# Causal attention of an eight-core transformer kernel: the last two periods in another order, with four score banks instead of two

**Trace summary.** One profiled execution on the slowest core, in us unless ns is written; L12 is line 12 of the kernel. 1 busy time (PEld: TensorE's weight loads), 2 busy tenths in 40 slices (PEclk: granted clock), 3 DMA queues, 4 the chain that ended last, 5 costly groups with the idle time before them and its releaser, 6 DMA issues. The chain is left out here.

```text
span 267.8 us, 4902 instructions; the slowest of 8 cores (266.9 to 267.8 us)
## 1 busy us (share of the span) xinstructions
PE 251.0 (94%) x1700; PEld 189.4 (71%) x1700; DVE 176.6 (66%) x424; ACT 145.1 (54%) x271; POOL 131.4 (49%) x193
## 2 busy tenths in 40 slices
PE   7988889798999999999889999999999999799995
PEld 5646556556556678778556776789989884599994
DVE  1477763767126799999795686779858562582563
ACT  4540545535574565356515757756656566578900
POOL 9538968688901199940080387459857400100000
PEclk9999999999999999999999999999999999999999
DMA  6793313220200404000014500000000000000000
GB/s 127 179 238 114 96 64 103 95 81 12 78 0 0 149 11 154 22 2 1 0 39 151 186 0 0 4 2 0 0 5 0 2 0 2 0 2 0 1 0 22
DMA packets 6456, 13.03 MB, mean 49 GB/s; under 512 B 1696, under 2 KB 4000, under 8 KB 6304
## 3 DMA queue, kind: packets, MB, share of 16 engines
q1 hardware_dynamic: 6432, 12.72, 16.2%
HBM read 12.59 MB, written 0.13 MB: 47 GB/s over the span
## 5 line engine op out<-in xcount | busy, mean ns | idle before, releaser
L638 ACT ACTIVATE cau_pT<-ps 128x512 f32<-128x512 f32 (+1 forms) x48 | 24.4, 530 | 28.5 <-PE ps L537 28.1
L1214 DVE CUSTOM_DVE_ANT_0 ps<-ps,rel_diag 128x512 f32<-128x512 f32 x32 | 22.3, 700 | 15.5 <-PE ps L937 14.1
L698 DVE TENSOR_REDUCE cau_negmax<-ps 128x2 f32<-128x256 f32 (+3 forms) x32 | 25.6, 821 | 8.9 <-PE ps L513 8.7
L1118 ACT ACTIVATE rel_probs<-ps,rel_negmax 128x512 f32<-128x512 f32 x32 | 22.0, 691 | 11.7 <-DVE rel_negmax L1214 11.2
L67 PE MATMUL ps<-idle 128*128 128x256 bf16 x163 | 24.7, 291 | 2.7 <-DVE ln_modulated L368 1.2
L1123 ACT COPY rel_pT<-ps 128x512 f32<-128x512 f32 x31 | 18.1, 584 | 11.8 <-PE ps L1018 11.8
L1509 PE MATMUL ps<-h_hi,up_hi 128*128 128x512 f32 (+1 forms) x68 | 24.0, 354 | 0.0
L1911 POOL TENSOR_TENSOR up_lo<-raw,up_hi 128x512 fp32r<-128x512 f32 (+1 forms) x18 | 22.9, 1273 | 1.4
L1510 PE MATMUL ps<-h_lo,up_hi 128*128 128x512 f32 (+1 forms) x68 | 23.1, 340 | 0.0
L1511 PE MATMUL ps<-h_hi,up_lo 128*128 128x512 f32 (+1 forms) x68 | 23.1, 339 | 0.0
L67 PEld LDWEIGHTS ps<-idle 128*128 128x128 bf16 x163 | 16.5, 106 | 7.2 <-DVE ln_modulated L368 1.8
(11 more groups left out here) (311 smaller groups left out, 668.2 us busy)
## 6 DMA issues: line engine op xcount, KB each, us to landing
raw<-in_up SPq DMA_DIRECT2D x8, 512.0 KB, 4.7
down<-in_down SPq DMA_DIRECT2D x1, 2176.0 KB, 10.3
raw<-in_down SPq DMA_DIRECT2D x2, 512.0 KB, 3.8
const_own<-in_own SPq DMA_DIRECT2D x1, 522.0 KB, 5.5
wqk<-in_wqk SPq DMA_DIRECT2D x1, 512.0 KB, 5.9
raw<-in_pe SPq DMA_DIRECT2D x1, 512.0 KB, 3.7
raw<-in_wp SPq DMA_DIRECT2D x1, 512.0 KB, 4.6
wqk<-in_wqk SPq DMA_DIRECT2D x1, 384.0 KB, 5.0
```

Source lines behind the costliest of these rows:

```text
L638: act.activation(pT[:, (g * HG + h) % NPT, kind * T:kind * T + w], exp_bank(n)[:, 0:w], ACT.Exp, scale=SCALE).then_inc(exp_ready, 1)
L698: ve.tensor_reduce(negmax[:, i, col:col + QW + 1:QW], ps[:, first:first + 2, 0:(i + 1) * P], AX_X, ALU.max, negate=True).then_inc(max_read ...
L1118: act.activation(probs[:, n % 2, i, :], S(i), ACT.Exp, bias=negmax[:, n, i:i + 1], scale=-1.0).then_inc(exp_ready, 1)
L1214: ve.tensor_tensor_reduce(S(i), S(i), diag_of(n, i), -1.0, -NEG, ALU.add, ALU.min, negmax[:, n, i:i + 1]).then_inc(max_ready, 1)
```

**Old kernel.**

- median of 3 runs: 269.78 us
- the profiled execution's own time: 269.65 us
- its span, slowest core (core 3): 267.8 us
- spans of the 8 cores: 266.9 to 267.8 us
- granted TensorE clock, mean of each core: 0.999 to 1.000 of 2.4 GHz
- TensorE busy: 94% of the span
- VectorE, ScalarE, GpSimd busy: 66%, 54%, 49%
- period 3 and the values of group 3: about 66.7 to 79.0 us of the span
- end of the block: about 81.5 us

**Computes.**

```python
q = (x @ Wq).reshape(b, t, h, d) * scale
k = (x @ Wk).reshape(b, t, h, d) * scale
v = (x @ Wv).reshape(b, t, h, d)
dot = jnp.einsum('bqhd,bkhd->bhqk', q, k)
dot = jnp.where(causal[None, None], dot, -jnp.inf)
attn = jax.nn.softmax(dot, axis=-1)
out = jnp.einsum('bhqk,bkhd->bqhd', attn, v).reshape(b, t, h * d)
return out @ Wo
x = x + ga * attention(h)
```

**Modification.** In periods 0 to 2 nothing stands in another place except the gates' preparation, which leaves period 2. In period 3, which gets a function of its own (`last_scores`), the values of group 2 are cut in four and put among the key scores: part 0 before unit 0, part 1 after unit 1, part 3 after unit 2, part 2 after unit 3. The gates are spread after unit 5, the sums of group 2 come after unit 6, and part 0 of group 3's values after unit 10. Period 4 (`end`) has parts 1, 3 and 2, four idle products (six before, and they now stand ahead of the sums), the sums and behind them `turn_x`. The key scores of group 3 use four banks in turn, 4, 5, 0 and 3, so that unit u waits for the exponential of u - 4. ACT copies group 2's output after its exponential of unit 4 (after unit 2 before), and in period 4 loads the square root's table after its copy of group 3's output (before it until now). DVE does spread_gates, select and scale_weights in this order right behind add_maxima of period 3.

```diff
@@ -448,7 +448,8 @@
         score_banks = lambda s: (0, 1) if s % 2 == 0 else (2, 3)
-        exp_bank = lambda u: ps[:, 4 + u % 2, :]
+        LAST = (NG - 1) * NST
+        exp_bank = lambda n: ps[:, 4 + n % 2, :] if n < LAST else ps[:, (4, 5, 0, 3)[(n - LAST) % 4], :]
@@ -516,8 +517,6 @@
                 pe.wait_ge(k_stacked, min(g + 2, NG))
-                if g == NG - 1:
-                    pe.wait_ge(output.gated_ready, 1)
@@ -528,7 +527,10 @@
-                wait_past(pe, exp_ready, g * NST + u - 1)
+                if g < NG - 1 or u < 2:
+                    wait_past(pe, exp_ready, g * NST + u - 1)
+                elif u >= 4:
+                    pe.wait_ge(exp_ready, LAST + u - 3)
@@ -580,7 +578,36 @@
+            def last_scores(g):
+                turn_maxima(g)
+                values(g - 1, 0)
+                for u in range(NST):
+                    key_scores(g, u)
+                    if u == 1:
+                        values(g - 1, 1)
+                    elif u == 2:
+                        values(g - 1, 3)
+                    elif u == 3:
+                        values(g - 1, 2)
+                    elif u == 5:
+                        spread_gates()
+                    elif u == 6:
+                        sums(g - 1)
+                    elif u == 10:
+                        values(g, 0)
+
+            def end(g):
+                values(g, 1)
+                values(g, 3)
+                values(g, 2)
+                keep_clock(pe, k, ps[:, 0, :], 4)
+                sums(g)
+                turn_x()
+
             def body(p):
+                if p >= NG - 1:
+                    last_scores(p) if p < NG else end(p - 1)
+                    return
@@ -602,18 +629,13 @@
                         elif u == 4:
-                            if p == NG:
-                                turn_x()
                             sums(p - 1)
-                            idle_products(p, 6)
-                    if p == NG - 2 and u == 3:
-                        spread_gates()
@@ -655,12 +677,10 @@
-                if p == NG:
-                    load_table(act, k, ACT.Sqrt)
-                    if u == 2 and tail:
+                    if u == (4 if p == NG - 1 else 2) and tail:
                         copy_out(p - 1)
@@ -668,6 +688,8 @@
+                if p == NG:
+                    load_table(act, k, ACT.Sqrt)
@@ -736,16 +758,14 @@
-                if p == NG - 2:
+                if p == NG - 1:
                     ve.wait_ge(*start["flags"])
                     spread_gates()
-                if p == NG:
                     selection.select(ve)
+                    scale_weights()
                 for s in range(NS):
-                    if p == NG - 2 and s == 5:
-                        scale_weights()
```

More of the change, by code:

```diff
@@ L565, in turn_x @@
                     pe.matmul(TOK[t], xP[:, t * P:(t + 1) * P], k["ident"], start=True, stop=False, skip_group_check=True)
-            def idle_products(p, count):
-                if p == NG:
-                    keep_clock(pe, k, ps[:, 0, :], count)
             def before():
```

**After the run.** About level: a run takes 0.42% less time than it did.

The changed kernel took 268.55 us (median of 10 runs; the kernel before 269.65 us in its 10): a ratio of 0.9958 with a 95% interval of 0.9948 to 0.9968, or 1.1 us less.

What follows compares the result with a forecast made beforehand. TensorE and ACT were taken to wait in turn over two PSUM banks in the last periods of causal attention. 0.30 + 0.76 + 0 = 1.06 us off 269.65 gave 268.6 us, range 267.8 to 269.4.

Steps and rivals of the forecast that it cites:

- Period 2, 0.30: With the gates' product gone from period 2, the sums start 0.30 us earlier and the turned maxima follow by as much.
- Waits, 1.94: From group 2's values to the end of group 3's: 11.83 us less 9.89 of TensorE work, 1.94 of waits all gone.
- Gates' product, at most 0.30: Moved into period 3, the product costs TensorE at most 0.30 us there, what it was worth in period 2.
- Cuts, 0.26 each: Each extra place in period 3 where key scores split the values costs 0.26 us; three cost 0.78.
- Period 3 as a whole, 0.76: Saving in period 3: 1.94 of waits less 0.30 for gates, 0.78 for cuts and 0.10 for the copy, 0.76 us.
- Order worth nothing by itself: In period 3, the order of TensorE's pieces gains 0 us so long as none waits.
- The block's end, nothing: From the last copy to the next block, moving x and the table load wins or loses nothing: 0.07 won, 0.17 lost.
- the first (waits change place): Rival, chance 0.17: TensorE waits at other points of period 3, half the 1.94 stays, 0.09 us gained, 269.5 us.
- The second (cuts are hidden): Rival, chance 0.12: cutting the values in period 3 costs nothing, 0.78 us more gained, 267.8 us.
- the main rival of the experiments: In period 3, values among the scores, starting exponentials early, are what removes the waits; four banks alone at most 0.4 us faster.
- The third: Rival, chance 0.05: ACT's table load decides the block's end; paid once more, ACT comes 1.04 us after TensorE, 269.6 us.
- The fourth: Rival, chance 0.04: TensorE's clock falls to 1.2 GHz in the next block, 5.97 us more, 274.6 us.

Runs made afterwards that it cites:

- e3_gates_back: Changed kernel with the gates' product and DVE's two gate steps back in period 2, select staying in period 3; 268.39 to 268.95 us with all cores at full clock.
- e1_banks_only: Kernel before with only the four banks for period 3's key scores and their wait for unit u - 4, all orders kept; 267.98 us, ratio 0.9938.
- e6_group2_whole: Changed kernel with group 2's values in one piece before unit 0, ACT's copy before its first exponential, sums after unit 1; 267.50 us, ratio 0.9920.
- e7_both_whole: Changed kernel with group 2's values whole before unit 0 and group 3's values all together behind unit 11; 267.47 us, ratio 0.9921.
- e2_two_banks: Changed kernel with its new order but two banks again and the wait for the exponential of u - 2; 269.02 us, ratio 0.9978.
- e9_whole_two_banks: Changed kernel with both groups' values whole, but two banks and the wait for the exponential of u - 2; ratio 0.9991 (0.9931 to 1.0051).
- e8_x_split: Changed kernel with both groups' values whole, plus two tiles of x turned ahead of group 3's sums replacing idle products, two behind; ratio 0.9854 (0.9757 to 0.995).

**Why the prediction was right.**

The forecast was 268.6 us from a sum of 1.06 us; measured are 268.55 us and 1.1 us, by distances 1.14. The mechanism was right: waits of two banks go, TensorE's own work is left, and cuts cost. That the sum came so near is in part luck, since two terms were mis-sized in opposite directions. Its terms:

- **Period 2, 0.30: measured 0.26.** Shown by `e3_gates_back`, which takes 0.25 of it back. The sums did start when the copy let them, and the shift reached the maxima nearly whole.
- **Waits, 1.94: mis-sized, they were about 2.25.** This is the step that failed most. `e1_banks_only` has the old order: the values of group 3 end 74.78 + 2.36 - 66.89 = 10.25 behind the start of group 2's, where it was 11.83, and 0.67 of that is a new wait, so 11.83 - 10.25 + 0.67 = 2.25 us of waiting went. The ledger called 9.89 us work, and it was 9.58. Its slots were read in a trace in which TensorE was being held up, and some of that was in them: the sums, taken as 0.50, are 72.38 - 71.97 = 0.41 without waits, and units of the three kinds, taken as 0.38, 0.43 and 0.28, are 0.36, 0.41 and 0.25 (72.99 - 72.63, 73.76 - 73.35, 72.63 - 72.38).
- **Gates' product, at most 0.30: it takes 0.43.** What it was worth in period 2 was no bound, since there the copy became late next. With the wait for the copy (0.10 forecast, 0.08 measured) it makes 0.51 instead of 0.40. And the two are not independent: without the product the wait grows to 0.51 (`e3_gates_back`).
- **Cuts, 0.26 each: measured 0.27 to 0.29** (`e6_group2_whole`, `e7_both_whole`). The Trainium skill (TensorEngine Tiling (Array Packing), Key Properties) says that changing the tiling mode drains TensorE. The traces agree in that each change costs time; a drain as such they don't show. Without the three cuts and the copy's wait the kernel is 0.9 us faster.
- **Period 3 as a whole, 0.76: measured 0.90.** By the measured terms it is 2.25 - 0.51 - 3 x 0.27 = 0.93.
- **Order worth nothing by itself: right with four banks,** shown by unit 0, which may start at 1.00 or 2.29 without harm. With two banks it isn't so: the new order is 0.34 us shorter although the product is in it (`e2_two_banks`), and 0.37 shorter than the order of `e9_whole_two_banks`.
- **The block's end, nothing: measured 0.02 lost.** TensorE arrives at 2.19 where I had up to 2.31; ACT at 2.10 (2.07 forecast), DVE at 1.98 (1.94).
- **DVE in period 3, nothing: right,** though the queue took 4.1 us (67.41 to 71.55) instead of 3.02.

Of the rivals, the first (waits change place) is in part what happens where the order isn't changed: 0.67 of the 2.25 come back before the sums in `e1_banks_only`. In the changed kernel it was 0.08. (Its own sum, 0.09 gained, gives 269.6 us, not 269.5.) The second (cuts are hidden) and the main rival of the experiments fell. The third came within 0.09 us: ACT's load is next in line at the block's end, and `e8_x_split` makes it the last. The load cost 1.28 and the small activation followed 0.01 behind it, so the added drain was not there in this place. The fourth: the clock stayed at 1.00 in the stretch behind.

What the prediction didn't say outright, though its sum held it, is that the first edit alone would be faster than the whole: 1.94 less a wait of some 0.6, against 0.30 more and 1.18 less.

**What to carry to other kernels.**

Where two engines hand work to and fro through two buffers, count the work of the one that is to be the bound in slots from start to start and compare it with the stretch: the rest is waiting, and here a deeper queue removed it in all three orders. Read the slots where that engine isn't held up; read beside waits they came out 0.02 to 0.09 us too long each, and 0.31 us of waiting passed for work. Once the waits are gone, take out the interleaving that was there to fill the waits, for each change of kind on TensorE costs (here 0.27 to 0.29 us). And two costs that lead to the same meeting point, such as a product and a copy ahead of the sums, are not added: test what is left when one of them goes.

**What the runs showed that was not expected.**

The second half of DVE's select (L1356) took 2.13 us in period 3, from 69.42 to 71.55, where it had taken 0.95 in the kernel before. GpSimd splits weights at that time, on core 1:

```profile
69.94 1.34 POOL L1931 TENSOR_TENSOR down_lo<-raw,down_hi 128x512 fp32r<-128x512 f32 x1
```

GpSimd's subtraction runs from 69.94 to 71.28, and DVE's pair of instructions, each with two inputs in SBUF, ends 0.27 after it. This fits what the Trainium skill says (SBUF — State Buffer, SBUF: two separate sides): DVE and GpSimd share a pair of ports as an exclusive lock, which a DVE instruction with two SBUF inputs needs beside a GpSimd instruction that reads SBUF, and the loser waits for a whole instruction. In the kernel before GpSimd's last subtraction ended at 74.35, and the pair at 74.08 had its 0.95 almost alone. The gates' pair in the kernel before looked alike: 1.56 us, of which the first instruction took 0.34 and the second 1.30, with GpSimd's subtraction running from 54.47 to 55.80. The longer select cost nothing here, because the scaling waits for TensorE until 72.59. That GpSimd is the cause was not tried by an experiment of its own.
